# The product with V in four blocks of 128 queries, set between the score matmuls

## The chip, the cores and the metric

The kernel runs on one core of a Trainium2 chip. TensorE (PE) multiplies: a weight load puts the stationary operand into its 128 x 128 array, a matmul streams the moving operand through it, and the result goes to a bank of PSUM (8 banks of 512 float32 values per partition). VectorE (DVE), ScalarE (ACT) and GpSimd (POOL) do the rest, SyncE (SP) issues DMAs, and the engines wait for each other on semaphores. The metric is the device time in microseconds (us), median of several runs.

## What is computed

Two layers over 1024 tokens of width 512. Layer 0 is a block-masked linear map and a feed-forward network with 4-bit weights, layer 1 an attention with sign weights and a routed sign feed-forward network. The change touches only the core of the attention:

```
scores = jnp.einsum('bhqd,bhkd->bhqk', q, k) / np.sqrt(HEAD_DIM)   # 32 heads of 16, 8 KV heads
attn = jax.nn.softmax(scores, axis=-1)                             # over 1024 keys
out = jnp.einsum('bhqk,bhkd->bhqd', attn, v)
```

## The kernel before

**Units and steps.** The attention is cut into 16 units: 8 KV heads times 2 halves of 512 queries. A unit holds the 4 query heads of its KV head (`REP`). It runs in 8 steps (`TT`), and step s covers the 128 keys of tile s. `attend` (L1403) is PE's program for one unit, written out for all 16.

**Three kinds of PE work in a step.**
- `score_cols` (L1288), the *column scores*: for one head, 128 keys by 512 queries, with the keys on the partitions of the result. One matmul of 50 rows. PE issues those of step s+1 during step s. They go to three PSUM banks in turn (`KEYBANKS`), and `key_bank_free` waits until ACT has read the bank's last content (`exp_done`). ACT makes exponentials of them (L720) into the SBUF tile `PR`, which has two buffers, by s % 2.
- `score_rows` (L1269), the *row tiles*: 128 queries by 1024 keys, as two halves c = 0, 1 of 512 keys, each one matmul of 48 rows into its own bank. DVE takes the maximum over the 1024 keys (L998). The maxima belong to the next units; they are negated, transposed on PE (`maxima`, L1282, matmul at L1285) and later become two more rows of the keys' product, so that the exponentials are of scores minus the maximum.
- `weigh` (L1299), the *product with V*: four matmuls, one per head, each with 128 keys as rows and 32 columns of the array (16 of V and ones for the denominator), over the 512 queries. `tile_position` puts the four heads on four groups of 32 columns, so that they run side by side, and all add into bank 6 over the 8 steps. In float32 each is two weight loads and two matmuls in the trace.

The column scores and row tiles use the lower or the upper 64 rows of the array (`LANES`), and neighbours in the order lie on different halves, so that they run in pairs. The product uses all 128 rows and 32 columns.

**What sets the order.** Each engine runs its own instructions in the order of the program. In a step PE has: column score 0, row tile halves (0,0) and (0,1), column scores 1 and 2, row half (1,0), column score 3, row half (1,1), and then the product. `weigh` waits until the four exponentials of its step are done. In step 0 of a unit it also waits for `vs_done` (POOL has copied V) and, from the second unit on, for `ot_done`: ACT copies bank 6, the finished output of the unit before, into `OT` (L725), and it does so behind its first exponential of step 1, whose column score PE issues in step 0. `weigh` counts `pv_done` up, on which ACT waits before it overwrites a buffer of `PR`.

**Around it.** Ahead of the attention PE runs a front of row tiles for the first unit and a half, with four full-array matmuls between (L1448, sums for the output scale). In the last two units three portions of the end stages (`end_tick`, L1337) run behind steps.

Of the kernel before, what the change touches and what calls it, by code (L numbers as in the profile page):

```python
# [24 lines left out]
P = 128  # L25
TOK, DIM, HID = 1024, 512, 1376
TT = TOK // P
# [5 lines left out]
REP = HEADS // KVH  # L33
# [23 lines left out]
def build(nc, A, out):  # L57
    with ExitStack() as ctx:
        sems = {}

        def sem(name):
            if name not in sems:
                sems[name] = ctx.enter_context(nc.semaphore(name))
            return sems[name]
# [77 lines left out]
        VS = rt("VS", [P, 2, TT, 32], F32)  # L142
# [18 lines left out]
        PR = rp("PR", [P, 2, REP, DIM], F32)  # L161
# [52 lines left out]
        PS = ctx.enter_context(nc.psum_tensor("PS", [P, 8, DIM], F32))  # L214
# [914 lines left out]
        def _(pe):  # L1129
# [12 lines left out]
            def three(dst, stat, mov, first, last):  # L1142

                pe.matmul(dst, stat[0], mov[0], start=first, stop=False)  # L1144
                pe.matmul(dst, stat[0], mov[1], start=False, stop=False)  # L1145
                return pe.matmul(dst, stat[1], mov[0], start=False, stop=last)  # L1146
# [4 lines left out]
            for t in range(TT):  # L1151
# [4 lines left out]
                for k in range(KT):  # L1156
                    if t == 0:
                        pe.wait_ge(sem("w0l_done"), k + 1)
                    ins = three(PS[:, 2 + t % 2], (XNH[:, k, ts], XNL[:, k, ts]), (W0H[:, k], W0L[:, k]),
                                k == 0, k == KT - 1)  # L1160
# [8 lines left out]
                if 1 <= t < 7:  # L1169
# [3 lines left out]
                    if n < 4:  # L1173
                        for T in range(4):
                            ins = pe.matmul(PS[:, 5, T:T + 1], a[:, P * T:P * T + P], ONES[:, 0:1],
                                            start=(n == 0 and T == 0), stop=(n == 3), skip_group_check=True)
                    else:
                        for kk in range(2):
                            b = a[:, 2 * P * kk:2 * P * kk + 2 * P]
                            pe.matmul(PS[:, 5, 4:5], b[:, 0:P], ONES[:, 0:1], start=False,  # L1180
                                      stop=(n == 5 and kk == 1), skip_group_check=True)
                            ins = pe.matmul(PS[:, 4, 0:P], ONES[:], b[:, P:2 * P], start=(n == 4 and kk == 0),
                                            stop=(n == 5 and kk == 1))
                    ins.then_inc(sem("abs_used"), 1)
            for half in range(2):
                h0, h1 = HALVES[half], HALVES[half + 1]
                for h in range(h0, h1):
                    par = h % 2
                    pe.wait_ge(sem("wl_done"), h + 1)
                    for c in range(CH):  # L1190
# [15 lines left out]
                        for w in range(2):  # L1206
                            if n == 0 and w == 1:
                                transpose(seq[(2, TT - 1)])
                            for k in range(KT):
                                ins = three(PS[:, 2 * pair + w], (WH[:, par, w, k], WL[:, par, w, k]),  # L1210
                                            (XNH[:, k, cs], XNL[:, k, cs]), k == 0, k == KT - 1)
                        ins.then_inc(sem("up_done"), 1)
                for t in range(TT):
# [8 lines left out]
                    for s in range(h1 - h0):  # L1222
                        if t % QT == 0:
                            pe.wait_ge(sem("hl_done"), 2 * (h0 + s) + 1 + t // QT)
                        if t == 0:
                            pe.wait_ge(sem("w2l_done"), h0 + s + 1)
                        ins = three(PS[:, bank], (HH[:, s, ts], HL[:, s, ts]), (W2H[:, s], W2L[:, s]),
                                    s == 0, s == h1 - h0 - 1)
# [40 lines left out]
            def score_rows(n, slot, g, i, c, first):  # L1269

                b = 2 + 2 * (i % 2)
                if c == 0 and not first:
                    pe.wait_ge(sem("max_done"), n - 1)
                at = LANE * (i % LANES)
                j, qt = i // LANES // QT, i // LANES % QT
                ins = pe.matmul(PS[:, b + c], QS[at:at + SROWS, slot, j, P * qt:P * qt + P],  # L1276
                                keys(n < MAXT if isinstance(n, int) else False, g)[at:at + SROWS, DIM * c:DIM * c + DIM],
                                start=True, stop=True)
                if c == CH - 1:
                    ins.then_inc(sem("score_done"), 1)  # L1280

            def maxima(U, par):  # L1282
                pe.wait_ge(sem("nm_done"), U + 1)
                key_bank_free(pe, max_turn(U))
                pe.transpose(PS[0:2 * MAXT, key_bank(max_turn(U)), 0:P], f32(NM[:, par]).rearrange("p a e i -> p (a e i)"),  # L1285
                             ID[:]).then_inc(sem("nmt_done"), 1)

            def score_cols(U, s, j):  # L1288

                turn = key_turn(U, s, j)  # L1290
                if s == 0 and j == 0:
                    pe.wait_ge(sem("m_loaded"), U * (16 * LANES) + 16 * LANES)
                key_bank_free(pe, turn)
                at = LANE * (HEAD_AT[j] % LANES)
                pe.matmul(PS[:, key_bank(turn)], keys(U == 0, U & (KVH - 1))[at:at + MROWS, P * s:P * s + P],  # L1295
                          QS[at:at + MROWS, U & (RING - 1), HEAD_AT[j] // LANES], start=True, stop=True).then_inc(
                              sem("keyscore_done"), 1)

            def weigh(U, par, s, first):  # L1299

                pe.wait_ge(sem("exp_done"), U * (TT * REP) + REP * (s + 1))
                if s == 0:
                    pe.wait_ge(sem("vs_done"), U + 1)
                    if not first:
                        pe.wait_ge(sem("ot_done"), U)
                for j in range(REP):
                    at = 32 * HEAD_AT[j]
                    ins = pe.matmul(PS[at:at + 32, 6], VS[:, par, s], PR[:, s % 2, j], start=(s == 0),  # L1308
                                    stop=(s == TT - 1), tile_position=(0, at))
                ins.then_inc(sem("pv_done"), 1)  # L1310


            def turn_o(t):
# [89 lines left out]
            def attend(U, par, first, last, left):  # L1403

                for s in range(TT):
                    def cols(j):
                        if s + 1 < TT:
                            score_cols(U, s + 1, j)
                        elif not last:
                            score_cols(U + 1, 0, j)  # L1410

                    def rows(e, c):
                        i = AHEAD + 2 * s + e
                        if i < left:
                            V = U + 1 if i < MAXT else U + 2
                            if i == MAXT and c == 0:
                                pe.wait_ge(sem("qs_loaded"), V * QS_SEM + QS_SEM)
                            score_rows(U * MAXT + MAXT + i, V & (RING - 1), V & (KVH - 1), i % MAXT, c, False)

                    if s == CHAIN and left >= MAXT:  # L1420
                        maxima(U + 1, 1 - par)
                    cols(0)
                    rows(0, 0)
                    rows(0, 1)
                    cols(1)
                    cols(2)
                    rows(1, 0)
                    cols(3)
                    rows(1, 1)
                    weigh(U, par, s, first)  # L1430
                    if isinstance(U, int) and (U, s) in TICK_AT:
                        end_tick(TICK_AT.index((U, s)))

# [3 lines left out]
            for n in range(MAXT + AHEAD):  # L1437
# [5 lines left out]
                if n >= MAXT and n % 2 == 0:  # L1443
# [4 lines left out]
                    ins = pe.matmul(PS[:, 6], ONES[:], RAWO[:, k], start=(k == 0), stop=(k == KT - 1))  # L1448
# [6 lines left out]
            for j in range(REP):  # L1455
                score_cols(0, 0, j)
            pe.wait_ge(sem("sob_means"), 1)
            attend(0, 0, True, False, 2 * MAXT)
            attend(1, 1, False, False, 2 * MAXT)
            for U in range(2, UNITS - 2):  # L1460
                attend(U, U % 2, False, False, 2 * MAXT)
# [85 lines left out]
```

## Time and profile before

| | before |
|---|---|
| median of 3 runs | 789.16 us (788.87 to 792.87) |
| the profiled execution | 788.97 us |
| its span, first to last instruction | 787.2 us |
| PE busy | 695.6 us, 88% |
| DVE busy | 614.2 us, 78% |
| ACT busy | 394.6 us, 50% |
| mean granted clock of PE | 0.929 |

The profile is of one execution. A weight load (PEld) has its own records beside the matmuls (PE). The granted clock is a share of 2.4 GHz: 1.00 or, throttled, 0.50, which is 1.2 GHz. "Idle before, and releaser" says how long an engine stood still ahead of a row and what ended that by the semaphores; an engine that had finished long before is not the cause. "issue" means that no wait shows.

### The profile page before, as it was taken

What the parts mean: (1) busy time and instruction counts of PE and PEld (TensorE: products, weight loads), DVE (VectorE), ACT (ScalarE), POOL (GpSimd) and SP (SyncE); (2) the same over time, 40 slices, a digit from 0 to 9 for tenths busy, and PEclk for the clock granted to TensorE, in tenths of its full rate; (3) what the DMA queues carried; (4) which work ended last, traced back from release to release, by engine and by line L of the source; (5) the groups of instructions that cost most, each with busy time, mean ns of one, the idle gap of its engine ahead of it and who ended that gap; (6) DMA issues with size and microseconds to landing.
All of it is one profiled execution on the core that took longest, in us unless ns stands there. A gap on an engine that the chain in (4) does not pass through costs nothing.

```text
span 787.2 us, 10362 instructions
## 1 busy us (share of the span) xinstructions
PE 695.6 (88%) x3658; PEld 413.8 (53%) x3658; DVE 614.2 (78%) x855; ACT 394.6 (50%) x754; POOL 170.3 (22%) x158
## 2 busy tenths in 40 slices
PE   3989999999999984999999999999999988768776
PEld 2767777878788841333333333333333334456654
DVE  6898878257767864599898999999999851889973
ACT  2432232012321330298887888878888777323222
POOL 3442321121301320122030202020200000334442
PEclk9998999999999965599999999999999999877778
DMA  9613434012000489010101000000000000000001
GB/s 302 140 53 95 107 94 118 17 57 77 1 0 1 122 107 134 23 27 15 24 7 25 18 22 21 22 22 22 22 22 22 2 2 1 0 1 0 15 35 59
DMA packets 18619, 36.46 MB, mean 46 GB/s; under 512 B 4364, under 2 KB 5676, under 8 KB 18060
## 3 DMA queue, kind: packets, MB, share of 16 engines
q1 hardware_dynamic: 18572, 35.84, 18.8%
q8 instruction: 29, 0.48, 0.2%
q14 instruction: 18, 0.15, 0.1%
HBM read 23.39 MB, written 2.10 MB: 32 GB/s over the span
## 4 chain that ended last, share of the span: by engine, by line
PE 50%; DVE 21%; ACT 11%; issue 7%; DMA 4%; POOL 3%; SPq 2%; POOLq 0%; DVEq 0%
PE PS L1308 15%; PE PS L1295 14%; ACT sb_PR L720 8%; PE PS L1144 4%; PE PS L1146 4%; PE PS L1145 4%; DMA sb_KS<-sb_KP 3%; DVE sb_W2F L874 2%; DVE sb_MX L998 2%; DVE sb_XN L820 2%; PE PS L1333 2%; PE PS L1276 2%; PE PS L1334 2%; DVE sb_XE L1079 1%; DVE sb_N L865 1%
## 5 line engine op out<-in xcount | busy, mean ns | idle before, releaser
L998 DVE TENSOR_REDUCE sb_MX<-PS 128x1 f32<-128x1024 f32 x256 | 301.3, 1219 | 49.1 <-PE PS L1276 48.9
L720 ACT ACTIVATE sb_PR<-PS 128x512 f32<-128x512 f32 x512 | 265.9, 604 | 55.5 <-PE PS L1295 54.7
L1276 PE MATMUL PS<-sb_KS,sb_QS 48*128 48x512 f32 x480 | 186.9, 474 | 10.0 <-DMA sb_KS<-sb_KP 9.5
L1295 PE MATMUL PS<-sb_QS,sb_KS 50*128 50x512 f32 x480 | 172.6, 446 | 18.4 <-ACT sb_PR L720 9.4
L1295 PEld LDWEIGHTS PS<-sb_QS,sb_KS 50*128 50x128 f32 x480 | 77.6, 184 | 151.5 <-ACT sb_PR L720 130.7
L1308 PE MATMUL PS<-sb_PR,sb_VS 128*32 128x512 f32 x1024 | 137.2, 608 | 1.2
L1276 PEld LDWEIGHTS PS<-sb_KS,sb_QS 48*128 48x128 f32 x480 | 80.5, 189 | 23.3 <-issue 10.4
L1144 PE MATMUL PS<-sb_XNH,sb_WH 128*128 128x512 f32 x176 | 70.5, 400 | 7.0 <-POOL sb_WL L444 5.6
L1145 PE MATMUL PS<-sb_XNL,sb_WH 128*128 128x512 f32 x176 | 69.5, 395 | 0.0
L1146 PE MATMUL PS<-sb_XNH,sb_WL 128*128 128x512 f32 x176 | 69.3, 394 | 0.0
L444 POOL TENSOR_TENSOR sb_WL<-sb_WF,sb_WH 128x1024 fp32r<-128x1024 f32 x11 | 26.1, 2376 | 76.1 <-ACT sb_WH L584 76.1
L1144 PEld LDWEIGHTS PS<-sb_XNH,sb_WH 128*128 128x128 f32 x176 | 33.6, 191 | 16.8 <-POOL sb_WL L444 7.7
L506 POOL COPY sb_VS<-sb_V 128x128 f32 (+1 forms) x16 | 4.7, 291 | 171.5 <-PE PS L1308 171.3
L1308 PEld LDWEIGHTS PS<-sb_PR,sb_VS 128*32 128x32 f32 x1024 | 20.6, 108 | 34.4 <-ACT sb_PR L720 24.4
L1146 PEld LDWEIGHTS PS<-sb_XNH,sb_WL 128*128 128x128 f32 x176 | 33.6, 191 | 7.2
L1145 PEld LDWEIGHTS PS<-sb_XNL,sb_WH 128*128 128x128 f32 x176 | 33.6, 191 | 6.7
L432 POOL TENSOR_TENSOR sb_RSTD<-sb_MV,sb_NHALF 128x1 f32<-128x1 f32 (+2 forms) x26 | 15.3, 587 | 100.2 <-DVE sb_MV L952 37.0
L538 POOL TENSOR_TENSOR sb_EL<-sb_EF,sb_EH 128x512 fp32r<-128x512 f32 x16 | 22.2, 1386 | 65.1 <-ACT sb_EH L709 65.1
L617 ACT ACTIVATE sb_W2H<-sb_W2F 128x512 fp32r<-128x512 f32 x11 | 7.0, 632 | 57.1 <-DVE sb_W2F L874 30.0
L1144 PE MATMUL PS<-sb_W2H,sb_HH 128*128 128x512 f32 x88 | 34.8, 396 | 0.0
L1146 PE MATMUL PS<-sb_W2H,sb_HL 128*128 128x512 f32 x88 | 34.3, 390 | 0.0
L1145 PE MATMUL PS<-sb_W2L,sb_HH 128*128 128x512 f32 x88 | 34.3, 389 | 0.0
(189 smaller groups left out, 1066.0 us busy)
## 6 DMA issues: line engine op xcount, KB each, us to landing
sb_QS<-sb_QP SPq DMA_DIRECT2D x96, 64.0 KB, 2.2
sb_P<-in_p SPq DMA_DIRECT2D x22, 256.0 KB, 2.8
sb_S<-in_s SPq DMA_DIRECT2D x22, 256.0 KB, 4.2
sb_KS<-sb_KP SPq DMA_DIRECT2D x6, 512.0 KB, 16.7
sb_S<-in_s SPq DMA_DIRECT2D x44, 64.0 KB, 2.4
sb_X<-in_x SPq DMA_DIRECT2D x4, 512.0 KB, 9.0
out<-sb_ZO SPq DMA_DIRECT2D x8, 256.0 KB, 2.0
sb_RAW<-in_wqkv SPq DMA_DIRECT2D x6, 256.0 KB, 4.6
```

Of the source, the lines that this page charges most:

```text
L444: pool.tensor_tensor(WL[:, par], WF[:].rearrange("p (w k) o -> p w k o", w=2), f32(WH[:, par]), ALU.subtract).then_inc(sem("wl_done"), 1)
L538: pool.tensor_tensor(EL[:, kind, t % 2], EF[:, kind, t % 2], f32(EH[:, kind, t % 2]), ALU.subtract).then_inc(sem(f"le{kind}_done"), 1)
L720: act.activation(PR[:, s % 2, j], PS[:, key_bank(key_turn(U, s, j))], ACT.Exp, scale=float(HD) ** -0.5).then_inc(sem("exp_done"), 1)
L820: ins = dve.tensor_scalar(dst[:, C], src[:, C], MV[:, t, 0:1], RSTD[:, t:t + 1], ALU.subtract, ALU.mult)
L874: dve.tensor_tensor(W2F[:], N2[:], S2[:, par], ALU.mult).then_inc(sem("w2f_done"), 1)
L998: dve.tensor_reduce(MX[:, par, i % LANES, i // LANES:i // LANES + 1], PS[:, b:b + 2], mybir.AxisListType.XY, ALU.max).then_inc(sem("max_do ...
L1144: pe.matmul(dst, stat[0], mov[0], start=first, stop=False)
L1145: pe.matmul(dst, stat[0], mov[1], start=False, stop=False)
L1146: return pe.matmul(dst, stat[1], mov[0], start=False, stop=last)
L1276: ins = pe.matmul(PS[:, b + c], QS[at:at + SROWS, slot, j, P * qt:P * qt + P], keys(n < MAXT if isinstance(n, int) else False, g)[at:at + ...
L1295: pe.matmul(PS[:, key_bank(turn)], keys(U == 0, U & (KVH - 1))[at:at + MROWS, P * s:P * s + P], QS[at:at + MROWS, U & (RING - 1), HEAD_AT[ ...
L1308: ins = pe.matmul(PS[at:at + 32, 6], VS[:, par, s], PR[:, s % 2, j], start=(s == 0), stop=(s == TT - 1), tile_position=(0, at))
```

## The change

`weigh` gets an argument `part`. Each call now takes 128 of the 512 queries (`qs`), for all four heads, into the matching 128 columns of bank 6. The waits stand in part 0, the count of `pv_done` in part 3. In `attend`, part 0 stands behind column score 0 and row half (0,0), part 1 behind column score 1 and row half (0,1), and so on. Row half (0,1) and column score 1 change places.

```
-            def weigh(U, par, s, first):
-                pe.wait_ge(sem("exp_done"), U * (TT * REP) + REP * (s + 1))
-                if s == 0:
-                    pe.wait_ge(sem("vs_done"), U + 1)
-                    if not first:
-                        pe.wait_ge(sem("ot_done"), U)
+            def weigh(U, par, s, first, part):
+                if part == 0:
+                    pe.wait_ge(sem("exp_done"), U * (TT * REP) + REP * (s + 1))
+                    if s == 0:
+                        pe.wait_ge(sem("vs_done"), U + 1)
+                        if not first:
+                            pe.wait_ge(sem("ot_done"), U)
+                qs = slice(P * part, P * part + P)
                 for j in range(REP):
                     at = 32 * HEAD_AT[j]
-                    ins = pe.matmul(PS[at:at + 32, 6], VS[:, par, s], PR[:, s % 2, j], start=(s == 0),
-                                    stop=(s == TT - 1), tile_position=(0, at))
-                ins.then_inc(sem("pv_done"), 1)
+                    ins = pe.matmul(PS[at:at + 32, 6, qs], VS[:, par, s], PR[:, s % 2, j, qs],
+                                    start=(s == 0 and part == 0), stop=(s == TT - 1 and part == 3),
+                                    skip_group_check=True, tile_position=(0, at))
+                if part == 3:
+                    ins.then_inc(sem("pv_done"), 1)
...
                     cols(0)
                     rows(0, 0)
+                    weigh(U, par, s, first, 0)
+                    cols(1)
                     rows(0, 1)
-                    cols(1)
+                    weigh(U, par, s, first, 1)
                     cols(2)
                     rows(1, 0)
+                    weigh(U, par, s, first, 2)
                     cols(3)
                     rows(1, 1)
-                    weigh(U, par, s, first)
+                    weigh(U, par, s, first, 3)
```

On PE one step within a unit stands in the program before as follows (L1295 is a column score, L1276 a row half, L1308 the product's four matmuls; `sb_PR` holds the exponentials, `sb_VS` V):

```order
L1295 MATMUL PS<-sb_QS,sb_KS 128x512
L1276 MATMUL PS<-sb_KS,sb_QS 128x512 x2
L1295 MATMUL PS<-sb_QS,sb_KS 128x512 x2
L1276 MATMUL PS<-sb_KS,sb_QS 128x512
L1295 MATMUL PS<-sb_QS,sb_KS 128x512
L1276 MATMUL PS<-sb_KS,sb_QS 128x512
L1308 MATMUL PS<-sb_PR,sb_VS 32x512 x4
```

The first half of the same step now (L1310 is the product):

```order
L1295 MATMUL PS<-sb_QS,sb_KS 128x512
L1276 MATMUL PS<-sb_KS,sb_QS 128x512
L1310 MATMUL PS<-sb_PR,sb_VS 32x128 x4
L1295 MATMUL PS<-sb_QS,sb_KS 128x512
L1276 MATMUL PS<-sb_KS,sb_QS 128x512
L1310 MATMUL PS<-sb_PR,sb_VS 32x128 x4
```

The one run of the product has become four short ones, and each pair of a column score and a row half now has the product on both sides; the second half of the step reads as the first.

In step 0 of a unit, with PE's waits, before:

```order
L1295 MATMUL PS<-sb_QS,sb_KS 128x512 [waits exp_done]
L1276 MATMUL PS<-sb_KS,sb_QS 128x512 [waits max_done]
L1276 MATMUL PS<-sb_KS,sb_QS 128x512
L1295 MATMUL PS<-sb_QS,sb_KS 128x512 [waits exp_done] x2
L1276 MATMUL PS<-sb_KS,sb_QS 128x512 [waits max_done]
L1295 MATMUL PS<-sb_QS,sb_KS 128x512 [waits exp_done]
L1276 MATMUL PS<-sb_KS,sb_QS 128x512
L1308 MATMUL PS<-sb_PR,sb_VS 32x512 [waits ot_done,vs_done,exp_done]
L1308 MATMUL PS<-sb_PR,sb_VS 32x512 x3
```

and now:

```order
L1295 MATMUL PS<-sb_QS,sb_KS 128x512 [waits exp_done]
L1276 MATMUL PS<-sb_KS,sb_QS 128x512 [waits max_done]
L1310 MATMUL PS<-sb_PR,sb_VS 32x128 [waits ot_done,vs_done,exp_done]
L1310 MATMUL PS<-sb_PR,sb_VS 32x128 x3
L1295 MATMUL PS<-sb_QS,sb_KS 128x512 [waits exp_done]
L1276 MATMUL PS<-sb_KS,sb_QS 128x512
```

The wait for `ot_done` has moved from the end of the step to behind its first pair, ahead of three column scores and three row halves. The orders on DVE, ACT, POOL and SP are unchanged.

## Rows read from the trace of the kernel before

**Rows 1.** The page: PE's busy us, share and count; its clock in 40 slices.

```profile
PE 695.6 (88%) x3658; PEld 413.8 (53%) x3658; DVE 614.2 (78%) x855; ACT 394.6 (50%) x754; POOL 170.3 (22%) x158
...
PEclk9998999999999965599999999999999999877778
```

**Rows 2.** Groups, 370 to 640 us: line, engine, shapes, count; busy, mean ns; idle before.

```profile
L998 DVE TENSOR_REDUCE sb_MX<-PS 128x1 f32<-128x1024 f32 x204 | 239.7, 1218 | 21.9 <-PE PS L1276 21.9
```

**Rows 3.** Timeline of one step, weight loads: start us, us, engine, line, operation, idle before.

```profile
485.30 0.18 PEld L1295 LDWEIGHTS PS<-sb_QS,sb_KS 50*128 50x128 f32 x1 [0.84 <-ACT sb_PR L720]
...
485.41 0.19 PEld L1295 LDWEIGHTS PS<-sb_QS,sb_KS 50*128 50x128 f32 x1
...
486.48 0.18 PEld L1295 LDWEIGHTS PS<-sb_QS,sb_KS 50*128 50x128 f32 x1 [0.43 <-ACT sb_PR L720]
...
486.91 0.16 PEld L1308 LDWEIGHTS PS<-sb_PR,sb_VS 128*32 128x32 f32 x8 [0.24 <-ACT sb_PR L720]
...
487.91 0.18 PEld L1295 LDWEIGHTS PS<-sb_QS,sb_KS 50*128 50x128 f32 x1 [0.84 <-ACT sb_PR L720]
```

**Rows 4.** Timeline, ACT: the four exponentials that this step's product reads.

```profile
483.22 2.06 ACT L720 ACTIVATE sb_PR<-PS 128x512 f32<-128x512 f32 x4 [0.20 <-PE PS L1295]
```

**Rows 5.** Timeline, weight loads around the transpose of the maxima, at full clock.

```profile
492.12 0.16 PEld L1308 LDWEIGHTS PS<-sb_PR,sb_VS 128*32 128x32 f32 x8 [0.24 <-ACT sb_PR L720]
493.11 0.09 PEld L1285 LDWEIGHTS PS<-sb_ID,sb_NM 128*32 128x32 f32 x1 [0.84 <-issue]
493.33 0.18 PEld L1295 LDWEIGHTS PS<-sb_QS,sb_KS 50*128 50x128 f32 x1
```

**Rows 6.** Timeline at clock 0.50: the transpose, a pair, the first product, its exponentials.

```profile
315.68 0.10 PEld L1285 LDWEIGHTS PS<-sb_ID,sb_NM 128*32 128x32 f32 x1 [0.65 <-issue]
316.01 0.50 PEld L1276 LDWEIGHTS PS<-sb_KS,sb_QS 48*128 48x128 f32 x2 [0.22 <-issue]
...
330.34 0.28 PEld L1295 LDWEIGHTS PS<-sb_QS,sb_KF 50*128 50x128 f32 x1 [0.26 <-ACT sb_PR L720]
...
331.06 0.20 PEld L1308 LDWEIGHTS PS<-sb_PR,sb_VS 128*32 128x32 f32 x8 [0.44 <-ACT sb_PR L720]
332.93 0.28 PEld L1295 LDWEIGHTS PS<-sb_QS,sb_KF 50*128 50x128 f32 x1 [1.66 <-issue]
...
333.76 2.06 ACT L720 ACTIVATE sb_PR<-PS 128x512 f32<-128x512 f32 x4 [1.99 <-PE PS L1295]
```

**Rows 7.** Timeline of step 0 of a unit: scores, exponential, output copy, product.

```profile
479.93 0.18 PEld L1295 LDWEIGHTS PS<-sb_QS,sb_KS 50*128 50x128 f32 x1 [0.84 <-ACT sb_PR L720]
...
480.47 0.60 ACT L720 ACTIVATE sb_PR<-PS 128x512 f32<-128x512 f32 x1 [0.54 <-PE PS L1295]
...
480.96 0.59 ACT L725 ACTIVATE sb_OT<-PS 128x512 f32<-128x512 f32 x1
481.11 0.18 PEld L1295 LDWEIGHTS PS<-sb_QS,sb_KS 50*128 50x128 f32 x1 [0.42 <-ACT sb_PR L720]
...
481.67 0.19 PEld L1308 LDWEIGHTS PS<-sb_PR,sb_VS 128*32 128x32 f32 x8 [0.36 <-issue]
```

**Rows 8.** Stretches: length, busy us of PE, PEld, DVE, ACT, POOL; clock; DMA.

```profile
282.50:283.50 1.00, 0.00 (x0) 0.00 (x0) 1.00 (x1) 0.97 (x2) 1.00 (x1) 0.87 1.08 188
316.00:320.00 4.00, 4.00 (x9) 1.50 (x8) 2.24 (x2) 0.27 (x1) 0.00 (x0) 0.50 0.11 29
320.00:325.00 5.00, 5.00 (x10) 2.00 (x8) 3.78 (x4) 0.00 (x0) 0.00 (x0) 0.50 0.28 66
331.00:334.40 3.40, 3.40 (x16) 1.03 (x14) 1.72 (x3) 1.41 (x4) 0.00 (x0) 0.50 0.00 0
334.40:337.00 2.60, 2.60 (x18) 1.01 (x16) 2.54 (x3) 2.57 (x6) 0.00 (x0) 0.99 0.00 0
```

**Rows 9.** The product's line: count, ns min/median/max, first and last start in us.

```profile
L1308 PE MATMUL PS<-sb_PR,sb_VS x1024: 589/593/1061, 331.1 to 674.7; 128*32 128x512 f32 x171
```

**Rows 10.** Stretch of the last unit with end work in it, columns as in rows 8.

```profile
654.40:675.30 20.90, 18.34 (x112) 7.82 (x110) 8.25 (x16) 14.45 (x28) 3.08 (x3) 1.00 0.01 1
```

## The prediction

> **What bounds the kernel now.** I read the page's busy shares and clock line first [rows 1]. TensorE (PE) is busy 88% of the span, and the long middle, slices 18 to 34 of 40, is the attention. There the granted clock is at the full level of 2.4 GHz; in the two slices before, it stands at the lower one of 1.2 GHz (0.50). The attention holds 128 steps (16 units of 8), each with four column scores, two row tiles in two halves each, four exponentials and one product with V; the groups of the stretch 370 to 640 us give 1.22 us for a row maximum [rows 2], two in a step, so VectorE (DVE) needs 2.44 us per step.
>
> Then I read one step in the timeline [rows 3]. From the weight load of one first column score (485.30) to the next (487.91) it lasts 2.61 us. Four pairs of a column score and a row half run side by side on the two halves of the array's rows. Inside the pairs, weight loads are pulled ahead: the second score's load starts at 485.41, 0.11 us behind the first's. Between the last pair and the product it is otherwise: the pair's load starts at 486.48, the product's first load at 486.91, 0.43 us later, and the next pair's at 487.91, another 1.00 us. The profile puts these two gaps on ScalarE (ACT). But the exponentials that the product reads are the batch that began at 483.22 and took 2.06 us [rows 4]; they were over 1.6 us before. So it is no wait for data. PE finishes one kind of block before it loads weights for the other. The transposes of the negated maxima show the same between other neighbours, with no exponential near: their load at 493.11 comes 0.99 us after the product's [rows 5], and the pair's 0.22 us after that.
>
> So a step is about 1.6 us of pairs, with one wait for an exponential in it (0.43 us idle ahead of 486.48), and 1.00 us of product. PE's order sets it, close above DVE's 2.44.
>
> **The change, part by part.** It removes no arithmetic. The product's four matmuls over 512 queries become sixteen over 128, in four blocks, each behind one pair. The loads of V are issued four times instead of once. One step has eight changes of kind instead of two.
>
> A pair by itself costs 0.43 us at the full clock (486.48 to 486.91) [rows 3]. Before, the four pairs overlapped each other's loads; that is lost. A block of 128 queries isn't in the trace. The full block costs 1.00 us at full clock; at 1.2 GHz its load starts at 331.06 and the next pair's at 332.93, 1.87 us [rows 6]. The streaming part doubles and the rest stays: streaming 0.87, fixed 0.13. A quarter is then 0.87/4 + 0.13 = 0.35 us at 2.4 GHz, and 1.74/4 + 0.13 = 0.57 us at 1.2 GHz. Bounds: 0.22 and 0.44 if nothing fixed stays, and from above the transpose block, 128 columns in one pass, 0.22 us at full clock [rows 5] and 0.33 us at half [rows 6], twice, as the product has two passes: 0.44 and 0.66. I take 0.35 and 0.57, which come from the same instruction. A pair at 1.2 GHz is 330.34 to 331.06, 0.72 us [rows 6].
>
> A step at full clock would be 4 x (0.43 + 0.35) = 3.12 us, at 1.2 GHz 4 x (0.72 + 0.57) = 5.16 us, against 2.61.
>
> The waits move too. The first block now stands behind the first pair, and it waits for all four exponentials of its own step. The last of them follows the fourth column score of the step before by 0.83 us at 1.2 GHz (332.93 to 333.76, [rows 6]) plus 0.60 for itself; PE gets there after pair, block and pair, 2.01 us. No stall. At full clock PE is there after 1.21 us, and score to exponential is 0.54 us (479.93 to 480.47) plus 0.60 [rows 7]: just in time, with 0.07 us to spare.
>
> In step 0 of a unit the first block also waits until ACT has copied the finished output out of the bank it will overwrite. That copy stands on ACT behind the first exponential of the next tile, whose score PE issues in this same step. The chain is in the same rows: score load 479.93, exponential 480.47, copy 480.96 for 0.59, the product's load 481.67, which is 1.74 us from the score. Before, the product stood at the end of the step and lost 0.13 us there (481.11 to 481.67 instead of 0.43). Now PE stands at it after one pair: 1.74 - 0.43 = 1.31 us idle at full clock; at 1.2 GHz 0.83 + 0.49 + 0.59 + 0.12 - 0.72 = 1.31 us as well. Behind the waiting block are queued the other three column scores and three row halves, so ACT and DVE get nothing. That is 15 units x (1.31 - 0.13) = 18 us.
>
> **The clock.** This decides between 3.12 and 5.16. The attention starts at 0.50. In the stretches 316 to 325 us PE is busy without a gap (4.00 of 4.00 and 5.00 of 5.00 us), with score rows and with full-array matmuls in between, each kind after its own load, and the clock stays at 0.50; it is 0.50 until 334.4, and 0.99 behind that [rows 8]. What came just before the rise is the first product, full array, 1.87 us in one piece [rows 6], and four pairs overlapped. The changed kernel has no such piece in the attention: at 1.2 GHz it alternates 0.72 us of a pair with 0.57 us of block, and of each the load and the end are not covered. It looks like 316 to 325, with a smaller streaming part still. I expect that the clock doesn't rise until the end stages. And should it rise, there are the 15 idle waits of 1.31 us: the fall at 283 us comes behind an idle stretch of PE (0.00 busy from 282.5 to 283.5) [rows 8].
>
> **The sum.** The product's records run from 331.1 to 674.7 us, 1024 of them, eight to a step [rows 9]. 126 whole steps x (5.16 - 2.61) = 321 us; the waits of step 0, 18 us; the last product at half clock 1 us; the work of the end stages that is woven into the last two units (18.34 us of PE work in 654.4 to 675.3 [rows 10], mostly attention) 0 to 6, taken as 3; less 2 us, since the first step before already ran at 1.2 GHz and the steps behind it waited on ACT. Together 341 us on the profiled execution's 788.97 us (span 787.2, median of the runs 789.16): **1130 us**. The bounds of the block alone (step 4.64 to 5.52) give 1065 to 1175.
>
> **Rivals.** (1) The clock rises as before and holds. For it: no long idle stretch stands in the changed attention, and PE stays busy by the profile's count. Against it: 316 to 325 us. Price: 126 x (3.12 - 2.61) = 64, plus 18: 871 us. The Trainium skill, "TensorE: Matmul & The Clock Gate", section "Why this matters for your kernels", says that keeping TensorE busy continuously is what brings the full clock and that idle gaps lose it; by that rule this rival is what happens, and the busy 316 to 325 us at 0.50 speak against it. (2) The clock is up for part of the attention, for instance until the first wait that lets it fall: 871 to 1130, around 1000. (3) Not slower: loads are pulled ahead across the kinds too, and the 0.43 and 1.00 had another cause. The loads and ends are then covered, PE needs under 2 us per step, and DVE's 2.44 becomes the bound: 14 units with row tiles x 8 x 0.17 = 19 us gained; of the wait in step 0 about half is caught up by PE's slack, 15 x 0.7 = 11 us lost: 781 us, and the clock rises as before, as the stream is dense. It decides from whether a product's load starts about 0.1 us behind the pair's load or 0.4 us or more. The Trainium skill, "TensorE: Matmul & The Clock Gate", section "Step-by-step: what each phase is for", says that the engine pulls weight loads ahead of running matmuls when the row groups don't conflict or the load goes to the background buffer; by that alone 781 us would come out. The trace has this inside the pairs, not between the kinds [rows 3]; the Trainium skill, "TensorEngine Tiling (Array Packing)", section "Key Properties", sides with the trace: "Changing tiling mode (not just tile) drains the TensorE".
>
> **How the numbers follow.** Forecast 1130 us: 0.76. Rival 2: 0.08, spread from 871 to 1130. Rival 1: 0.08. Rival 3: 0.06, half of it beyond 0.5% faster, half within (0.5% is about what a measurement of this kernel can tell from no change). 0.02 for what I don't see, of which 0.01 within 0.5%. The range runs from 1000, half of rival 2, up to 1175, the upper bound of the block: 0.80. Faster 0.03, same 0.04, slower 0.93.
>
> **What would show it.** In the changed profile the clock should be 0.50 from 283 us until the end stages. The product should have 4096 records of about 0.38 us, its load some 0.72 us behind the pair's, and the pair's 0.57 us behind the product's. DVE and ACT should fall to about half busy in the attention. In step 0 of a unit PE should idle about 1.3 us ahead of the first block. The forecast is wrong if the clock line reads 1.00 in the attention (then 871), and its working is wrong if a product's load starts 0.1 us behind the pair's.

## The result, and the profile after

| | before | after |
|---|---|---|
| median | 789.01 us (788.77 to 792.87) | 1130.8 us (1128.29 to 1134.22) |
| ratio, 95% interval | | 1.4321 (1.4276 to 1.4366) |
| the profiled execution, its span | 788.97, 787.2 us | 1134.22, 1132.4 us |
| mean granted clock of PE | 0.929 | 0.657 |

The page of the changed kernel, its busy shares, its clock line in 40 slices and the main groups (against [rows 1, 2]):

```profile
PE 1041.1 (92%) x6730; PEld 539.1 (48%) x6730; DVE 626.3 (55%) x855; ACT 435.7 (38%) x754; POOL 169.2 (15%) x158
...
PEclk9989999999565555555555555555555555557878
...
L998 DVE TENSOR_REDUCE sb_MX<-PS 128x1 f32<-128x1024 f32 x256 | 312.6, 1224 | 354.4 <-PE PS L1276 354.4
L720 ACT ACTIVATE sb_PR<-PS 128x512 f32<-128x512 f32 x512 | 305.3, 597 | 361.5 <-PE PS L1295 361.5
...
L1295 PE MATMUL PS<-sb_QS,sb_KS 50*128 50x512 f32 x480 | 377.8, 787 | 0.0
L1310 PE MATMUL PS<-sb_PR,sb_VS 128*32 128x128 f32 x4096 | 331.2, 417 | 19.7 <-ACT sb_OT L725 19.0
```

From 328 us on the clock is at 0.50 through the attention; it rises again in the last unit, where portions of the end stages stand between (0.50 in 1005 to 1010 us, 1.00 in 1015 to 1020; the last product starts at 1022.8). DVE and ACT do the same work as before but now stand idle for over 350 us each ahead of these instructions, and it is PE that they wait for. The product has 4096 records of 417 ns. PE itself is busier than before, 92%.

One stretch of the changed kernel's timeline, weight loads of PE (against [rows 3]):

```profile
702.31 0.20 PEld L1310 LDWEIGHTS PS<-sb_PR,sb_VS 128*32 128x32 f32 x8 [0.44 <-issue]
702.89 0.28 PEld L1295 LDWEIGHTS PS<-sb_QS,sb_KS 50*128 50x128 f32 x1 [0.38 <-issue]
...
703.61 0.20 PEld L1310 LDWEIGHTS PS<-sb_PR,sb_VS 128*32 128x32 f32 x8 [0.44 <-issue]
704.20 0.28 PEld L1295 LDWEIGHTS PS<-sb_QS,sb_KS 50*128 50x128 f32 x1 [0.38 <-issue]
...
704.92 0.20 PEld L1310 LDWEIGHTS PS<-sb_PR,sb_VS 128*32 128x32 f32 x8 [0.44 <-issue]
```

A block takes 0.58 us (702.31 to 702.89), a pair 0.72 us (702.89 to 703.61). Two of both take 2.61 us (702.31 to 704.92), so four make 5.22 us per step. No wait for data is left in them ("issue").

Step 0 of a unit (against [rows 7]), and who ended PE's idle time before the product's matmuls over the whole run (us, times):

```profile
673.79 0.28 PEld L1295 LDWEIGHTS PS<-sb_QS,sb_KS 50*128 50x128 f32 x1 [0.38 <-issue]
...
674.62 0.60 ACT L720 ACTIVATE sb_PR<-PS 128x512 f32<-128x512 f32 x1 [0.71 <-PE PS L1295]
675.11 0.59 ACT L725 ACTIVATE sb_OT<-PS 128x512 f32<-128x512 f32 x1
675.82 0.23 PEld L1310 LDWEIGHTS PS<-sb_PR,sb_VS 128*32 128x32 f32 x8 [1.74 <-ACT sb_PR L720]
675.85 0.65 PE L1310 MATMUL PS<-sb_PR,sb_VS 128*32 128x128 f32 x8 [1.26 <-ACT sb_OT L725]
```

```profile
  ACT sb_OT L725: 19.0, 15
```

Score, exponential, copy, product follow each other as worked out, and PE idles 1.27 us in each of 15 units (19.0/15).

The clock around the start of the attention (stretch: length, busy us of PE, PEld, DVE, ACT, POOL; clock; DMA; against [rows 8]):

```profile
318.00:321.00 3.00, 3.00 (x7) 0.85 (x7) 1.07 (x2) 0.00 (x0) 0.00 (x0) 0.50 0.25 60
321.00:324.40 3.40, 2.97 (x7) 1.10 (x8) 3.40 (x4) 0.00 (x0) 0.00 (x0) 0.97 0.33 77
324.40:328.00 3.60, 2.72 (x10) 1.06 (x8) 2.26 (x2) 2.66 (x6) 2.18 (x2) 1.00 0.00 0
328.00:331.00 3.00, 2.94 (x28) 1.17 (x28) 1.23 (x1) 1.31 (x4) 0.58 (x1) 0.51 0.00 0
...
400.00:500.00 100.00, 97.47 (x744) 36.16 (x744) 46.99 (x44) 46.72 (x81) 7.50 (x8) 0.50 0.06 13
```

Here one thing differs from the expectation. In this execution the clock did rise at 321 us, in the front, and it fell again at 328, behind some microseconds in which PE stood idle for a quarter of the time (2.72 of 3.60 us busy), just as the first blocks began. Then it stays at 0.50, with PE busy 97% of the time (97.47 of 100 us). The first unit has no wait for an output copy, so this fall was not one of the 15 waits.

### The profile page after: what moved, and what is told of

Its sections match the earlier page's. It is cut to its first block, busy times and chain, and to the rows that moved or that the text cites. A ratio compares the mean times of both kernels' runs of the same rounds, so it can differ in the third digit from the quotient of the medians.

```text
span 1132.4 us, 16506 instructions
## 1 busy us (share of the span) xinstructions
PE 1041.1 (92%) x6730; PEld 539.1 (48%) x6730; DVE 626.3 (55%) x855; ACT 435.7 (38%) x754; POOL 169.2 (15%) x158
## 4 chain that ended last, share of the span: by engine, by line
PE 73%; DVE 13%; ACT 4%; issue 3%; DMA 3%; POOL 2%; SPq 2%; POOLq 0%; DVEq 0%
PE PS L1295 32%; PE PS L1310 26%; PE PS L1144 3%; PE PS L1146 3%; PE PS L1145 3%; DMA sb_KS<-sb_KP 2%; DVE sb_W2F L874 2%; DVE sb_XN L820 1%; PE PS L1337 1%; PE PS L1338 1%; ACT sb_PR L720 1%; DVE sb_XE L1079 1%; DVE sb_N L865 1%; DVE sb_HF L922 1%; DVE sb_UU L916 1%
## 5 line engine op out<-in xcount | busy, mean ns | idle before, releaser
L998 DVE TENSOR_REDUCE sb_MX<-PS 128x1 f32<-128x1024 f32 x256 | 312.6, 1224 | 354.4 <-PE PS L1276 354.4
L720 ACT ACTIVATE sb_PR<-PS 128x512 f32<-128x512 f32 x512 | 305.3, 597 | 361.5 <-PE PS L1295 361.5
L1276 PE MATMUL PS<-sb_KS,sb_QS 48*128 48x512 f32 x480 | 373.3, 783 | 9.9 <-DMA sb_KS<-sb_KP 9.5
L1295 PE MATMUL PS<-sb_QS,sb_KS 50*128 50x512 f32 x480 | 377.8, 787 | 0.0
L1310 PE MATMUL PS<-sb_PR,sb_VS 128*32 128x128 f32 x4096 | 331.2, 417 | 19.7 <-ACT sb_OT L725 19.0
L1295 PEld LDWEIGHTS PS<-sb_QS,sb_KS 50*128 50x128 f32 x480 | 136.0, 283 | 180.4 <-issue 177.3
L1310 PEld LDWEIGHTS PS<-sb_PR,sb_VS 128*32 128x32 f32 x4096 | 102.2, 138 | 241.1 <-issue 213.4
L1276 PEld LDWEIGHTS PS<-sb_KS,sb_QS 48*128 48x128 f32 x480 | 133.9, 282 | 15.9 <-issue 10.4
L472 POOL TENSOR_TENSOR sb_QP<-sb_YP,sb_QP 128x512 fp32r<-128x512 f32 x8 | 10.2, 1277 | 181.9 <-ACT sb_QP L664 181.9
```

What stands on the lines that cost most here:

```text
L720: act.activation(PR[:, s % 2, j], PS[:, key_bank(key_turn(U, s, j))], ACT.Exp, scale=float(HD) ** -0.5).then_inc(sem("exp_done"), 1)
L998: dve.tensor_reduce(MX[:, par, i % LANES, i // LANES:i // LANES + 1], PS[:, b:b + 2], mybir.AxisListType.XY, ALU.max).then_inc(sem("max_do ...
L1310: ins = pe.matmul(PS[at:at + 32, 6, qs], VS[:, par, s], PR[:, s % 2, j, qs], start=(s == 0 and part == 0), stop=(s == TT - 1 and part == 3 ...
```

## The experiments

The theory has three parts: (a) each change between pairs and product leaves a load and an end uncovered; (b) at 1.2 GHz nothing in the attention lifts the clock; (c) the idle wait in step 0 lets it fall if it is up. The rivals: the mere number of short matmuls and loads; the early wait alone; a clock that would hold once it is up. Apart from the first, the two halved versions and the kernel before with its clock lifted, each time is that of a single execution.

**The same four blocks, but all at the end of the step.**

```
-                    weigh(U, par, s, first, 0)
...
                     cols(3)
                     rows(1, 1)
-                    weigh(U, par, s, first, 3)
+                    for part in range(4):
+                        weigh(U, par, s, first, part)
```

> The product is split into the same four blocks of 128 queries, but all four stand at the end of the step, behind the fourth pair; the same 4096 matmuls and weight loads. Theory (it is the change between kinds of blocks that costs, and the clock follows from that): two changes per step as in the kernel before, loads pulled ahead inside the run of blocks, 2.6 to 2.7 us per step, clock 1.00 in the attention, 789 to 800 us. Rival (the number of short matmuls and weight loads costs): over 1000 us.

790.02 us, ratio to before 1.0025 (0.9988 to 1.0062). Its weight loads, and the stretch 360 to 640 us:

```profile
504.15 0.81 PEld L1310 LDWEIGHTS PS<-sb_PR,sb_VS 128*32 128x32 f32 x32 [0.25 <-ACT sb_PR L720]
505.16 0.18 PEld L1295 LDWEIGHTS PS<-sb_QS,sb_KS 50*128 50x128 f32 x1 [0.20 <-ACT sb_PR L720]
```

```profile
360.00:640.00 280.00, 266.18 (x4201) 172.36 (x4193) 255.20 (x248) 229.02 (x452) 33.56 (x39) 1.00 0.08 20
```

Four blocks in a row take 1.01 us (504.15 to 505.16), as the whole product did; the 32 loads lie behind running matmuls. The division and the number of instructions cost nothing that this interval shows. What costs is where the blocks stand: between the pairs, and early.

**The changed kernel, step 0 with its blocks at the end.**

```
-                    cols(0)
-                    rows(0, 0)
-                    weigh(U, par, s, first, 0)
...
+                    for n in range(4):
+                        cols(n)
+                        rows(n // 2, n % 2)
+                        if s:
+                            weigh(U, par, s, first, n)
+                    if s == 0:
+                        for part in range(4):
+                            weigh(U, par, s, first, part)
```

> The changed kernel, but in step 0 of each unit the four blocks stand at the end of the step, so that nothing waits early for the output copy. Theory: the 15 idle waits of 1.27 us go (19 us), and 16 steps are like those before. With the clock at 0.50 throughout, 1130 - 19 - 16 x 1.2 = 1092 us; if a step 0, which is as dense as in the kernel before, lifts the clock, nothing idle is left to let it fall, and the time is 1092 down to 789 + 112 x 0.52 = 847 us. Rival (the early wait alone is the loss): 789 to 800 us.

845.65 us. The clock around the first step 0 and in the attention, and the loads:

```profile
329.00:332.00 3.00, 3.00 (x36) 1.51 (x28) 0.80 (x1) 0.86 (x2) 0.00 (x0) 0.54 0.00 0
332.00:336.00 4.00, 4.00 (x56) 1.78 (x58) 3.17 (x3) 3.37 (x6) 0.00 (x0) 1.00 0.02 4
...
400.00:640.00 240.00, 239.04 (x3083) 108.78 (x3079) 193.11 (x182) 189.14 (x332) 31.46 (x35) 1.00 0.07 17
```

```profile
500.19 0.18 PEld L1295 LDWEIGHTS PS<-sb_QS,sb_KS 50*128 50x128 f32 x1 [0.20 <-issue]
...
500.62 0.16 PEld L1310 LDWEIGHTS PS<-sb_PR,sb_VS 128*32 128x32 f32 x8 [0.24 <-ACT sb_PR L720]
500.98 0.18 PEld L1295 LDWEIGHTS PS<-sb_QS,sb_KS 50*128 50x128 f32 x1 [0.20 <-issue]
...
503.34 0.18 PEld L1295 LDWEIGHTS PS<-sb_QS,sb_KS 50*128 50x128 f32 x1 [0.20 <-issue]
```

A pair is 0.43, a block 0.36 us, a step 3.15 us (500.19 to 503.34). One step in eight changed, and 285 of the 342 us are gone. The 57 us that stay are the uncovered loads and ends at full clock: 112 steps x (3.15 - 2.61) = 60. Part (a) is shown at its full-clock price; the rest of the loss is the clock and the early waits, some 19 us of them. Here too the clock rose in the front and fell behind it, but behind step 0 of the first unit, whose blocks stand in one run, it came back (0.54 in 329 to 332 us, 1.00 from 332), where the changed kernel stayed at 0.50.

**Lifting the clock ahead of the attention**, in the changed kernel. The six matmuls are extra work; the first product overwrites what they leave.

```
             pe.wait_ge(sem("sob_means"), 1)
+            for k in range(6):
+                pe.matmul(PS[:, 6], ONES[:], RAWO[:, k % KT], start=(k == 0), stop=(k == 5))
             attend(0, 0, True, False, 2 * MAXT)
```

> The changed kernel with six more full-array matmuls (ones by 512 columns, their result is overwritten) between the front and the attention, which lift the clock. Theory: clock 1.00 behind them and steps of 3.1 us until a wait of 1.3 us in step 0 of one of the first units lets it fall, then 5.2 us as before: 1060 to 1130 us. Rival (the clock holds once it is up): 871 + 6 = 877 us.

1125.96 us. Stretches of the first unit and behind it, and the weight loads at the start of the second unit:

```profile
338.00:362.00 24.00, 24.00 (x311) 10.40 (x303) 18.82 (x18) 20.52 (x38) 2.58 (x2) 1.00 0.10 21
362.00:364.00 2.00, 0.74 (x14) 0.36 (x10) 1.00 (x1) 1.43 (x3) 1.45 (x3) 1.00 0.12 18
364.00:368.00 4.00, 4.00 (x38) 1.46 (x30) 1.63 (x2) 1.64 (x3) 3.21 (x3) 0.51 0.01 4
400.00:960.00 560.00, 543.55 (x4126) 201.66 (x4126) 257.39 (x239) 258.41 (x443) 31.98 (x38) 0.50 0.04 9
```

```profile
361.99 0.18 PEld L1295 LDWEIGHTS PS<-sb_QS,sb_KS 50*128 50x128 f32 x1 [0.20 <-issue]
...
363.73 0.19 PEld L1310 LDWEIGHTS PS<-sb_PR,sb_VS 128*32 128x32 f32 x8 [1.55 <-ACT sb_PR L720]
```

The clock held through the first unit. At the first wait for the output copy (1.74 us from score to product, as in [rows 7]) PE was busy 0.74 of 2 us; the clock fell there and came back only in the last unit (0.50 in 400 to 960 us). So a clock that is up doesn't hold in this kernel, and part (c) is seen once.

**Both: lifted, and step 0 at the end.**

> Both: six full-array matmuls ahead of the attention, and in step 0 of each unit the four blocks at the end. Theory: the clock goes up and nothing idle lets it fall; 112 steps of 3.12 us and 16 of about 2.7: 789 + 112 x 0.52 + 6 = 853 us, which is the price of the changes of kind alone. Rival (the clock is the whole loss, changes of kind are covered at 2.4 GHz): 795 us. Rival (the clock falls without an idle wait too): over 1050 us.

856.59 us, 11 more than without the six matmuls. Their own price in the kernel before is this:

> The kernel before with the same six full-array matmuls ahead of the attention: what they cost by themselves where the attention lifts the clock anyway. Theory: six of 1.7 us at 1.2 GHz, less what runs faster behind them, 8 to 11 us: 797 to 800 us. Rival (a clock that is up sooner saves as much): 789 us.

794.09 us, ratio 1.0059 (1.0029 to 1.009), so 5 us rather than 8 to 11; what makes it less stays open. With step 0 dense, lifting the clock by hand brings nothing more.

**The copy ahead of the exponential, so that the wait is nearly gone while every block stays where the change put it.**

```
-                        if s == 1 and j == 0 and not first:
+                        if s == 0 and j == REP - 1 and not first:
                             act.wait_ge(sem("pv_done"), U * TT)
                             act.activation(OT[:, U - 1], PS[:, 6], ACT.Copy).then_inc(sem("ot_done"), 1)
```

> The changed kernel with all blocks in their places, but ScalarE copies the finished output ahead of the first exponential of step 1, not behind it, so that the wait in step 0 shrinks from 1.27 us to under 0.2 us at 1.2 GHz. Theory: no stretch of the attention lifts the clock, so it stays at 0.50 without any idle wait: 1130 - 15 x 1.2 = 1111 us. Rival (the idle waits alone keep it low): 850 to 865 us.

1110.71 us. The attention, without idle waits:

```profile
340.00:960.00 620.00, 618.81 (x4690) 230.46 (x4688) 290.33 (x272) 297.35 (x508) 40.45 (x46) 0.50 0.04 10
```

PE is busy for 618.81 of 620 us and its clock is 0.50 in all of them. So the waits by themselves cost their 20 us, and without them the clock stays down as well: part (b), up to the last unit, where it rose among the portions of the end stages (0.57 in 960 to 980 us, 1.00 in 980 to 1000).

**The copy first, and the clock lifted by the six matmuls.**

> The same with six full-array matmuls ahead of the attention, which lift the clock. Theory: with no idle wait over 0.4 us it holds; 3.12 us in all steps, 0.4 us of wait in 15 of them: 789 + 126 x 0.52 + 6 + 4 = 864 us. Rival (the changes of kind let it fall by themselves): about 1110 us.

880.71 us. The middle of its attention, a stretch in the last unit, and the first part of that, with a pause of PE in it:

```profile
360.00:640.00 280.00, 274.76 (x3469) 119.82 (x3461) 221.86 (x208) 215.05 (x373) 36.16 (x42) 1.00 0.07 17
...
726.00:754.00 28.00, 27.52 (x202) 11.94 (x201) 1.05 (x2) 13.87 (x25) 1.27 (x1) 0.57 0.00 1
...
726.00:729.70 3.70, 3.22 (x41) 1.39 (x36) 0.00 (x0) 2.78 (x6) 0.00 (x0) 1.00 0.00 0
```

The clock holds now for 15 units, though PE pauses 0.47 us at each output copy (7.1 us in 15). It falls in the last unit, behind the pause there of 0.48 us (727.3 to 727.8 us). That unit has no row tiles, so that a score runs alone where a pair ran; but scores ran alone from 713 us on already, and the clock was 1.00 in 713 to 727 us. So neither the pause nor the lone scores by themselves let it fall here. The fall explains about 10 of the 17 us over the expected 864 (28 us at 0.57, steps of 5.2 instead of 3.1); the rest stays open. Four kernels with the same blocks in the same places: neither remedy 1131 us, the lift alone 1126, the shorter wait alone 1111, both 881.

**The whole product behind the first pair.**

```
                     cols(0)
                     rows(0, 0)
+                    weigh(U, par, s, first)
                     rows(0, 1)
                     cols(1)
...
-                    weigh(U, par, s, first)
```

> The other half of the change alone: the product stays whole, 512 queries, two changes per step, but stands behind the first pair of the step. Theory: the changes cost nothing more, but the product now waits for exponentials whose scores were issued just ahead of it: about 3.1 us per step at full clock, 860 us; its early wait for the output copy is there too (1.31 us idle in step 0), and if that lets the clock fall, about 4.4 us per step until a dense stretch lifts it again, up to 1010 us. Rival (only the division costs): 789 to 800 us.

901.99 us. Weight loads of one step at full clock, and the clock in three stretches:

```profile
504.64 0.18 PEld L1276 LDWEIGHTS PS<-sb_KS,sb_QS 48*128 48x128 f32 x1 [0.84 <-issue]
...
506.88 0.16 PEld L1308 LDWEIGHTS PS<-sb_PR,sb_VS 128*32 128x32 f32 x8 [0.24 <-ACT sb_PR L720]
507.88 0.18 PEld L1276 LDWEIGHTS PS<-sb_KS,sb_QS 48*128 48x128 f32 x1 [0.84 <-issue]
```

```profile
440.00:447.00 7.00, 6.04 (x25) 1.82 (x24) 3.19 (x3) 3.15 (x7) 0.00 (x0) 0.55 0.04 9
447.00:475.00 28.00, 27.24 (x108) 9.34 (x104) 15.57 (x15) 13.72 (x28) 1.09 (x3) 0.62 0.07 15
475.00:500.00 25.00, 21.28 (x123) 7.49 (x122) 18.93 (x20) 16.67 (x34) 4.85 (x4) 1.00 0.02 5
```

The early place has a price of its own here: 3.24 us per step (504.64 to 507.88) at full clock. The clock goes down and up several times. It falls at 3 of the 15 waits for the output copy (15.0 us in all) and holds at the others. It rises again within the attention, in steps whose product is undivided; but one product in one piece is not enough for that: from 440.8 to 468.1 us six whole products ran at 0.50 (48 matmuls), with PE busy 26.86 of the 27.30 us, before it rose.

**Half as many changes of kind.** The blocks stand two and two, behind the second and the fourth pair, and in step 0 at the end.

```
-                    cols(0)
-                    rows(0, 0)
-                    weigh(U, par, s, first, 0)
...
+                    for n in range(4):
+                        cols(n)
+                        rows(n // 2, n % 2)
+                        if s and n % 2:
+                            weigh(U, par, s, first, n - 1)
+                            weigh(U, par, s, first, n)
+                    if s == 0:
+                        for part in range(4):
+                            weigh(U, par, s, first, part)
```

> Half the changes of kind: the blocks of 128 queries stand two and two, behind the second and the fourth pair (in step 0 of a unit all at the end). Theory: at full clock 2 x (0.43 + 0.24 of two overlapped pairs + 0.57 of two blocks) = 2.48 us per step, 0.13 less than before and just above VectorE's 2.44, so 789 - 112 x 0.12 = 775 us if the clock is up in the attention; at 0.50 it would be 2 x (0.72 + 0.43 + 1.0) = 4.3 us per step, 980 us. Rival (each change costs so much that no finer division can win, even at full clock): 789 us or more at clock 1.00.

776.09 us, ratio to before 0.9823 (0.9793 to 0.9853), 1.8% faster than the kernel before:

```profile
480.50 0.38 PEld L1310 LDWEIGHTS PS<-sb_PR,sb_VS 128*32 128x32 f32 x16 [0.37 <-ACT sb_PR L720]
481.08 0.18 PEld L1295 LDWEIGHTS PS<-sb_QS,sb_KS 50*128 50x128 f32 x1 [0.20 <-ACT sb_PR L720]
...
481.74 0.38 PEld L1310 LDWEIGHTS PS<-sb_PR,sb_VS 128*32 128x32 f32 x16 [0.37 <-issue]
```

```profile
360.00:640.00 280.00, 279.01 (x4367) 155.78 (x4365) 264.14 (x252) 246.58 (x470) 33.63 (x39) 1.00 0.08 20
```

A half step is 1.24 us (480.50 to 481.74), 2.48 per step, with 0.58 for two blocks. In the kernel before, the product in one piece left PE waiting for an exponential ahead of the fourth pair; with two halves the step has no such wait left, and the two further changes of kind cost less than it did.

**The same with step 0 divided too, and the copy first.**

> The version with two changes less per step than the changed kernel, for step 0 too: the blocks stand two and two behind the second and fourth pair in every step, and ScalarE copies the finished output ahead of the first exponential of step 1. Theory: step 0 falls from about 2.75 us to 2.48 and a wait of about 0.15, so 15 x 0.1 to 0.25 us less than the version with step 0 at the end (776.1 us): 772 to 775 us, clock 1.00 in the attention. Rival (the early step 0 lets the clock fall or stay down): over 800 us.

779.78 us, ratio 0.9864 (0.983 to 0.9898): no better than the last, and above the 772 to 775 that were expected. The front and the first steps of both, the version with step 0 at the end first, then this one:

```profile
283.00:340.00 57.00, 43.42 (x199) 19.29 (x199) 36.95 (x35) 13.78 (x25) 7.80 (x7) 0.58 0.59 80
```

```profile
283.00:340.00 57.00, 44.64 (x161) 19.14 (x161) 34.94 (x33) 11.63 (x21) 7.40 (x7) 0.52 0.58 79
```

With the first step divided the clock came up later in these two executions, 0.52 against 0.58 on the mean of these 57 us. Nor did the units get shorter: from the first output copy to the last, 14 units, it is 289.1 us (354.0 to 643.1) against 287.5 (352.7 to 640.2), and PE waits 4.3 us in all for the copies. The intervals of the two overlap, so which is better stays open.

## Why the prediction came out

**Where it held.** The two gaps in [rows 3], 0.43 and 1.00 us, were read as the price of a change of kind and not as the wait for ACT that the profile names. The block at 1.2 GHz was put at 0.57 us from two rows of the full block, between bounds 0.44 and 0.66; it measured 0.58. The pair, 0.72, measured 0.72. At full clock the kernel with step 0 at the end has 0.43 and 0.36 against 0.43 and 0.35. The wait in step 0 was put at 1.31 us and measured 1.27. DVE and ACT fell to 47% busy in the stretch 400 to 500 us, as foretold. The rule of the Trainium skill, "TensorEngine Tiling (Array Packing)", section "Key Properties", that changing the tiling mode drains the engine, agrees with the rows above: 0.72 us from a pair's load to the product's at 1.2 GHz, 0.43 at full clock.

**The sum, term by term.** Steps: 126 x (5.22 - 2.61) = 329 us, put at 321. Waits: 15 x (1.27 - 0.13) = 17 us, put at 18. Together 346 of the 345.3 us between the two profiled executions; the last product, the end stages and the first step, put at +2 together, left about nothing. That it comes out to 1 us is in part luck. The steps were put 8 us too low, and two things that the sum did not have made the time shorter: the first product stood at 328.1 us instead of 331.1, as the clock was up in the front, and the last 9 us of the attention ran at full clock, where the sum had them at half.

**Where it missed.** The step on the clock was right for the attention and wrong in a premise. It took the front of 316 to 325 us as a stretch that doesn't lift the clock ("It looks like 316 to 325"), and went on: "I expect that the clock doesn't rise until the end stages". In the changed kernel's profile the clock rose at 321 us in that very front, which the change doesn't touch, and fell at 328 behind idle time of PE. So the front was no proof that the attention stays low. That is shown by the 618.81 busy us at 0.50 once the waits were gone. The other half of the reason, that a product in one piece of 1.87 us stood ahead of the rise, is not enough either: with the whole product behind the first pair, six such pieces ran at 0.50 before the clock rose. What it is in the undivided step that lifts the clock stays open. And that a lifted clock would fall, which the prediction gave as a second reason, is shown in the run that lifted it; in the changed kernel itself it fell ahead of the first of these waits. One size was off as well: the product's records were put at about 0.38 us and took 0.417.

**The rivals.** "The clock rises and holds", 871 us, needs a clock that is up. That came with both remedies (881 us) and with step 0 at the end (846 us), but not in the changed kernel. By the Trainium skill, "TensorE: Matmul & The Clock Gate", section "Why this matters for your kernels", keeping TensorE busy continuously brings the full clock. The trace doesn't agree: by the profile's count, in which the ends of matmuls are modelled, PE was busy 618.81 of 620 us with the clock at 0.50. "Not slower", 781 us, needed loads pulled ahead across the kinds; none of the product's loads shown above does that.

## What to carry to other kernels

Where TensorE alternates between matmuls on different tiles of the array, count the changes: here each cost its weight load and its end in the open, while four short blocks in a row cost no more than one long one. Ask of every division of work what the finer mixture does to the clock, because the loss here was 57 us of changes at full clock and 285 us that came with the clock at half and the early waits. And look for what a moved block waits for in its rarest step: the wait in one step of eight was worth 17 to 20 us by itself, but the place of the blocks in that step decided over most of the loss, 846 against 1131 us. A division half as fine was faster than either kernel.

## What the runs showed of the hardware that was not expected

The front's code was the same in all of these kernels, yet the clock rose within it in the changed kernel (0.97 in 321 to 324.4 us) and not in the kernel before (0.50 up to 334.4, [rows 8]). In five of the twelve profiled executions it was 1.00 in 322 to 327 us, in the other seven 0.50. PE's clock is thus not settled by the program alone at such a place. It mattered little here, since it fell again at 328 us; whether a kernel's time ever hangs on such a rise is not shown.

Nor does the length of a pause settle whether the clock falls. In the run with the copy first and the lift it held through fourteen pauses of 0.47 us and fell behind the fifteenth, where scores stood alone between the blocks. With the whole product behind the first pair it held at 12 of 15 waits (15.0 us in all), and with the clock lifted alone it fell at the first wait of 1.3 us. So what PE does around a pause counts too; what exactly was not tested.
